# Another queue order for the unit of four heads in the second attention, and memsets before fewer of its maxima

### Which function is being tuned?

```python
def _L1_attn_ref(x, W_kqv, b_kqv, W_proj, b_proj, slopes):
    kqv = x @ W_kqv + b_kqv
    k, q, v = jnp.split(kqv, 3, axis=-1)             # 16 heads of 8
    ...
    attn = jnp.einsum('bqhd,bkhd->bhqk', q, k) * (1.0 / jnp.sqrt(jnp.float32(D)))
    bias = slopes[:, None, None] * jnp.tril(rel)     # rel = j - i
    bias = jnp.where(j > i, NEG_INF, bias)
    attn = jax.nn.softmax(attn + bias[None], axis=-1)
    y = jnp.einsum('bhqk,bkhd->bqhd', attn, v).reshape(b, s, e)
    return y @ W_proj + b_proj
```

### What was edited?

The lists MAXIMA, EXPS and TURNS get another order, and the queues of the three engines in the second attention are rewritten to it. ScalarE and VectorE each copy the same six groups of transposes as before, in another order. The waits of TensorE are now computed from the tiles that a step needs. The memset with its wait stays before seven of the sixteen maxima of a unit and goes from nine.

```diff
-MAXIMA = ((3, 0), (3, 1), (2, 1), (0, 1), (0, 0), (2, 0), (1, 0), (1, 1),
-          (2, 2), (3, 3), (0, 2), (3, 2), (0, 3), (1, 3), (1, 2), (2, 3))
-EXPS = ((3, 0), (0, 0), (2, 1), (2, 0), (2, 2), (1, 1), (0, 1), (3, 3),
-        (0, 2), (3, 1), (0, 3), (1, 0), (3, 2), (1, 3), (2, 3), (1, 2))
-TURNS = ((0, 1), (0, 0), (0, 2), (1, 1), (1, 2), (1, 0), (2, 2), (2, 0), (3, 0), (2, 1), (3, 2), (3, 1))
+MAXIMA = ((0, 1), (3, 1), (2, 0), (3, 0), (2, 1), (1, 0), (1, 1), (0, 0),
+          (3, 3), (3, 2), (2, 3), (1, 2), (0, 2), (1, 3), (2, 2), (0, 3))
+WAITING = ((0, 1), (1, 0), (1, 1), (3, 3), (2, 3), (1, 2), (1, 3))
+EXPS = ((3, 0), (0, 1), (1, 0), (1, 1), (2, 1), (3, 3), (2, 3), (3, 1),
+        (3, 2), (2, 0), (0, 2), (0, 0), (0, 3), (1, 3), (1, 2), (2, 2))
+TURNS = ((0, 1), (1, 0), (0, 2), (0, 0), (1, 2), (1, 1), (2, 0), (2, 2), (3, 0), (2, 1), (3, 1), (3, 2))
+BY_ACT = ((1, 0), (0, 2), (0, 0), (1, 2), (2, 0), (3, 0))
+BY_DVE = ((0, 1), (1, 1), (2, 2), (2, 1), (3, 1), (3, 2))
...
+def max_no(n, *tiles):
+    return 16 * n + 1 + max(MAXIMA.index(t) for t in tiles)
...
 # TensorE, unit n with the transposes of unit m = n - 1 (waits on the new order)
 if run:
     pe.wait_ge(st_ok, 2 * n + 2)
     if n > 0:
-        pe.wait_ge(max_ok, 16 * n - 1)
+        pe.wait_ge(max_ok, max_no(n - 1, (1, 2), (1, 3)))
     scores(n, 3, 0)
...
     if n > 0:
-        pe.wait_ge(max_ok, 16 * n)
+        pe.wait_ge(max_ok, max_no(n - 1, (2, 2), (2, 3), (0, 2), (0, 3)))
     scores(n, 2, 0)
     scores(n, 0, 0)
 if m >= 0:
+    pe.wait_ge(exp_ok, exp_no(m, (1, 0), (2, 0), (3, 0)))
+    if m > 0:
+        pe.wait_ge(td_ok, dve_no(m - 1, 3, 1))
+    turn(m, 0, 1)
+    pe.wait_ge(exp_ok, exp_no(m, (0, 1), (1, 1), (2, 1), (3, 1)))
+    if m > 0:
+        pe.wait_ge(td_ok, dve_no(m - 1, 3, 2))
+    turn(m, 1, 0)
+    pe.wait_ge(td_ok, dve_no(m, 0, 1))
     turn(m, 0, 2)
...
 if m >= 1:
     back(m - 1)
...
+turn(m, 0, 0); turn(m, 1, 2); scores(n, 1, 0); project(n + 1, 0)
...
+turn(m, 1, 1); turn(m, 2, 0); scores(n, 3, 1); turn(m, 2, 2); turn(m, 3, 0)
+project(n + 1, 1); turn(m, 2, 1); scores(n, 2, 1); scores(n, 0, 1); scores(n, 1, 1)
+turn(m, 3, 1); turn(m, 3, 2); mix(m, 0); mix(m, 1)
 if more:
     pe.wait_ge(st_ok, 2 * n + 4)
 if n % G4 == 0 and run:
     values(n // G4)
...
 if m >= 0:
-    pe.wait_ge(td_ok, 6 * m + 5)
-    mix(m, 1)
-    pe.wait_ge(td_ok, 6 * m + 6)
+    pe.wait_ge(td_ok, dve_no(m, 3, 2))
     mix(m, 2)
     mix(m, 3)
...
 # VectorE: maximum
-dve.wait_ge(s_ok, 12 * n + no + a % 2)
-nc.vector.memset(tick[:, 4 * a + i:4 * a + i + 1], 0.0)
+if (i, a) in WAITING:
+    dve.wait_ge(s_ok, 12 * n + no + a % 2)
+    nc.vector.memset(tick[:, 4 * a + i:4 * a + i + 1], 0.0)
 nc.vector.tensor_tensor_reduce(...)
...
 # VectorE's new queue: max = maximum(n, ...), copy = turned(m, ...)
+max 0,1; max 3,1; copy 0,1; max 2,0; max 3,0; divide(m - 1); max 2,1; max 1,0; max 1,1; max 0,0
+copy 1,1; stack(n + 1, 0); copy 2,2; max 3,3; max 3,2; copy 2,1; max 2,3; copy 3,1
+stack(n + 1, 1); max 1,2; copy 3,2; max 0,2; max 1,3; max 2,2; max 0,3; add
...
 # ScalarE's new queue: exp = exponential(n, ...), copy = turned(m, ...)
+take(m - 1); copy 1,0; copy 0,2; exp 3,0; copy 0,0; copy 1,2; exp 0,1; low(n + 1, 0); copy 2,0; exp 1,0
+copy 3,0; exp 1,1; exp 2,1; low(n + 1, 1); exp 3,3; exp 2,3; exp 3,1; exp 3,2; exp 2,0
+values or take_divided; exp 0,2; exp 0,0; exp 0,3; exp 1,3; exp 1,2; exp 2,2
```

More of the change, by code:

```diff
@@ L955, in bank_of, with exp_no, act_no, dve_no @@
                     return {3: (ps[a % 2], 0), 2: (ps[2 + a % 2], 0), 0: (ps[2 + a % 2], 384), 1: (ps[a % 2], 0)}[i]
+                def max_no(n, *tiles):
+                    return 16 * n + 1 + max(MAXIMA.index(t) for t in tiles)
+                def exp_no(n, *tiles):
+                    return 16 * n + 1 + max(EXPS.index(t) for t in tiles)
+                def act_no(n, a, j):
+                    return 6 * n + 1 + BY_ACT.index((a, j))
+                def dve_no(n, a, j):
+                    return 6 * n + 1 + BY_DVE.index((a, j))
                 with nc.Block() as block:
@@ L1049, in _ @@
                             if m >= 0:
-                                pe.wait_ge(td_ok, 6 * m + 1)
+                                pe.wait_ge(exp_ok, exp_no(m, (1, 0), (2, 0), (3, 0)))
[7 more added lines that the diff above has]
+                                pe.wait_ge(td_ok, dve_no(m, 0, 1))
                                 turn(m, 0, 2)
-                            if run:
-                                pe.wait_ge(max_ok, 16 * n + 2)
-                                scores(n, 1, 0)
                             if n % G4 == 1:
@@ L1063, in _ @@
                             if m >= 0:
[L1064 to L1067, removed]
+                                pe.wait_ge(exp_ok, exp_no(m, (0, 0)))
+                                pe.wait_ge(ta_ok, act_no(m, 1, 0))
+                                turn(m, 0, 0)
+                                pe.wait_ge(ta_ok, act_no(m, 0, 2))
                                 turn(m, 1, 2)
+                            if run:
+                                pe.wait_ge(max_ok, max_no(n, (3, 0), (3, 1)))
+                                scores(n, 1, 0)
                             if more:
@@ L1073, in _ @@
                             if m >= 0:
[L1074 to L1078, removed]
+                                pe.wait_ge(ta_ok, act_no(m, 0, 0))
+                                turn(m, 1, 1)
+                                pe.wait_ge(exp_ok, exp_no(m, (0, 2), (1, 2), (2, 2), (3, 2)))
+                                pe.wait_ge(ta_ok, act_no(m, 1, 2))
+                                turn(m, 2, 0)
                             if run:
[L1080 to L1083, removed]
+                                pe.wait_ge(max_ok, max_no(n, (1, 0), (1, 1)))
                                 scores(n, 3, 1)
                             if m >= 0:
-                                pe.wait_ge(ta_ok, 6 * m + 4)
-                                turn(m, 2, 0)
-                                pe.wait_ge(td_ok, 6 * m + 3)
+                                pe.wait_ge(td_ok, dve_no(m, 1, 1))
+                                turn(m, 2, 2)
+                                pe.wait_ge(ta_ok, act_no(m, 2, 0))
                                 turn(m, 3, 0)
-                                pe.wait_ge(ta_ok, 6 * m + 5)
-                                turn(m, 2, 1)
                             if more:
@@ L1095, in _ @@
                             if m >= 0:
-                                pe.wait_ge(ta_ok, 6 * m + 6)
+                                pe.wait_ge(td_ok, dve_no(m, 2, 2))
+                                turn(m, 2, 1)
+                            if run:
+                                pe.wait_ge(max_ok, max_no(n, (2, 0), (2, 1), (0, 0), (0, 1)))
+                                scores(n, 2, 1)
+                                scores(n, 0, 1)
+                                pe.wait_ge(max_ok, max_no(n, (3, 2), (3, 3)))
+                                scores(n, 1, 1)
+                            if m >= 0:
+                                pe.wait_ge(ta_ok, act_no(m, 3, 0))
+                                turn(m, 3, 1)
+                                pe.wait_ge(td_ok, dve_no(m, 2, 1))
                                 turn(m, 3, 2)
-                                pe.wait_ge(td_ok, 6 * m + 4)
-                                turn(m, 3, 1)
                                 pe.wait_ge(vs_ok, m // G4 + 1)
@@ L1103, in _ @@
                                 mix(m, 0)
-                            if run:
-                                pe.wait_ge(max_ok, 16 * n + 12)
-                                scores(n, 1, 1)
+                                pe.wait_ge(td_ok, dve_no(m, 3, 1))
+                                mix(m, 1)
                             if more:
@@ L1166, in _ @@
                             if m >= 0:
-                                turned(m, 0, 0)
+                                turned(m, 1, 0)
                                 turned(m, 0, 2)
@@ L1170, in _ @@
                                 exponential(n, 3, 0)
-                                exponential(n, 0, 0)
                             if m >= 0:
+                                turned(m, 0, 0)
                                 turned(m, 1, 2)
                             if run:
-                                exponential(n, 2, 1)
+                                exponential(n, 0, 1)
                             if more:
@@ L1178, in _ @@
                             if m >= 0:
-                                turned(m, 1, 0)
+                                turned(m, 2, 0)
                             if run:
-                                exponential(n, 2, 0)
+                                exponential(n, 1, 0)
                             if m >= 0:
-                                turned(m, 2, 0)
                                 turned(m, 3, 0)
                             if run:
```

(58 more changed lines are left out.)

### Where does the old version spend its time?

The page is one execution under the profiler, slowest core; times in us unless marked ns, Lnnn a source line. Parts: engine busy times, 40 slices in busy tenths (PEclk is TensorE's granted clock), DMA queues, the critical chain, the costliest instruction groups (busy, mean ns, idle before and its releaser), DMA issues. The chain is left out here.

```text
span 1922.0 us, 32078 instructions
## 1 busy us (share of the span) xinstructions
PE 1509.9 (79%) x10754; PEld 1114.0 (58%) x10754; DVE 1293.5 (67%) x5272; ACT 1030.5 (54%) x2452; POOL 659.0 (34%) x779
## 2 busy tenths in 40 slices
PE   6649999999999999876416951799999999641595
PEld 5526676676767667565316940566666666431595
DVE  6567777777777777564733538688888888574352
ACT  2317767767676676521102410698988898510241
POOL 1035545455454555410563641000000000046465
PEclk9859999999999999988657985699999999955798
DMA  8220000000000000001012531000000000101252
GB/s 183 74 65 1 1 2 1 1 1 2 1 1 2 1 1 1 1 13 44 30 53 70 118 47 30 1 1 1 2 2 1 2 1 1 45 26 53 68 121 29
DMA packets 75632, 52.86 MB, mean 28 GB/s; under 512 B 6408, under 2 KB 69642, under 8 KB 75472
## 3 DMA queue, kind: packets, MB, share of 16 engines
q1 hardware_dynamic: 59856, 40.62, 7.6%
q0 software_dynamic: 15616, 10.23, 3.8%
HBM read 28.25 MB, written 26.26 MB: 28 GB/s over the span
## 5 line engine op out<-in xcount | busy, mean ns | idle before, releaser
L539 POOL TENSOR_TENSOR a0prob<-a0prob,a0inv 128x512 f32<-128x512 f32 (+3 forms) x512 | 349.9, 720 | 331.4 <-DVE a0inv L743 331.4
L687 ACT ACTIVATE a0prob<-a0prob,a0nm 128x512 f32<-128x512 f32 (+3 forms) x512 | 281.7, 553 | 34.8 <-DVE a0nm L736 34.7
L1138 ACT ACTIVATE a1prob<-a1prob,a1nm 128x256 f32<-128x256 f32 (+3 forms) x512 | 248.9, 553 | 5.6 <-DVE a1nm L1224 5.6
L1224 DVE CUSTOM_DVE_ANT_0 a1prob<-a1ps,a1bias 128x512 f32<-128x512 f32 (+3 forms) x512 | 229.8, 486 | 24.3 <-issue 24.2
L736 DVE CUSTOM_DVE_ANT_0 a0prob<-a0ps,a0bias 128x512 f32<-128x512 f32 (+3 forms) x512 | 231.2, 482 | 1.4 <-issue 1.0
L994 PE MATMUL a1pt<-ident,a1prob 128*128 128x128 f32 x1280 | 188.3, 282 | 27.8 <-DVE a1PT L1233 19.3
L581 PE MATMUL a0pt<-ident,a0prob 128*128 128x128 f32 x1280 | 180.6, 280 | 5.8 <-POOL a0prob L539 5.1
L994 PEld LDWEIGHTS a1pt<-ident,a1prob 128*128 128x128 f32 x1280 | 142.9, 142 | 72.5 <-DVE a1PT L1233 26.7
L581 PEld LDWEIGHTS a0pt<-ident,a0prob 128*128 128x128 f32 x1280 | 140.6, 141 | 49.3 <-POOL a0prob L539 18.5
L1361 POOL MEMSET m2wg<- 128x128 f32 x1 | 0.2, 204 | 475.3 <-POOLq L72 475.3
L589 PE MATMUL a0pm<-a0PT,a0V 128*64 128x512 f32 (+3 forms) x1024 | 157.9, 445 | 0.0
(11 more groups left out here) (371 smaller groups left out, 3479.5 us busy)
## 6 DMA issues: line engine op xcount, KB each, us to landing
m1w<-in_W SPq DMA_DIRECT2D x24, 256.0 KB, 3.7
m2w<-in_W SPq DMA_DIRECT2D x24, 256.0 KB, 3.7
slots<-blank SPq DMA_DIRECT2D x16, 330.0 KB, 8.0
m1in<-slots SPq DMA_DIRECT2D x8, 330.0 KB, 3.6
m2in<-slots SPq DMA_DIRECT2D x8, 330.0 KB, 3.5
skew<-a0rows SPq DMA_DIRECT2D x1, 2056.0 KB, 9.8
x<-in_x SPq DMA_DIRECT2D x4, 512.0 KB, 6.1
a0bias<-skew SPq DMA_DIRECT2D x1, 2048.0 KB, 8.4
```

Of the source, the lines that this page charges most:

```text
L539: c = nc.gpsimd.tensor_tensor(s, s, inv[n % 2][a][:, i:i + 1].broadcast_to([P, (i + 1) * P]), ALU.mult)
L687: nc.scalar.activation(s, s, ACT.Exp, bias=negmax[n % 2][a][:, i:i + 1], scale=-1.0, accum_out=total[n % 2][a][:, i:i + 1]).then_inc(exp_o ...
L1138: nc.scalar.activation(s, s, ACT.Exp, bias=negmax[n % 2][a][:, i:i + 1], scale=-1.0).then_inc(exp_ok, 1)
L1224: nc.vector.tensor_tensor_reduce(out=prob[n % 2][a][:, START[i]:START[i] + w], in0=bank[:, at:at + w], in1=bias[:, n % G4 * G4 + a, S - w: ...
```

### How long did it take before?

| what | value |
|---|---|
| median of 3 runs | 1927.39 us (1925.1 to 1927.92) |
| profiled execution, its own time | 1923.69 us |
| its span in the trace | 1922.0 us |
| TensorE matmul busy | 1509.9 us (79%) |
| VectorE busy | 1293.5 us (67%) |
| ScalarE busy | 1030.5 us (54%) |
| GpSimd busy | 659.0 us (34%) |
| mean granted TensorE clock | 0.887 |

### What did the forecast say?

It took each of 32 units to be bounded by a ring of short waits, no engine full. Net 0.25 us a unit, 8 us, plus memsets, 3 to 6 us, was put at some 10 us: 1917 us, range 1898 to 1938.

### Did it help?

Run time went down by 0.9%.

| | before | after |
|---|---|---|
| median of 4 runs | 1926.24 us (1924.86 to 1927.92) | 1908.86 us (1907.74 to 1910.46) |
| profiled execution, its own time | 1923.69 us | 1909.6 us |
| its span in the trace | 1922.0 us | 1907.9 us |
| second attention, first projection to the next stage's first memset | 1208.3 to 1672.6, 464.4 us | 1210.0 to 1658.2, 448.1 us |

The ratio is 0.991, with a 95% interval of 0.9893 to 0.9927: 17.4 us faster by the medians. The second attention alone is 16.2 us shorter; its start differs by 1.8 us between the two traces, and what lies ahead of it was not changed.

A forecast was written before the change was run, and what follows sets the result against it.

The forecast's parts named there:

- a ring of short waits: Second attention, a unit of four heads, 13.8 us: no engine is full; each waits briefly for the others.
- VectorE's 1.7 us of waits: Per unit of the second attention: 0.66 us at maxima, 0.52 for transposes, 0.51 ahead of the division; another order can win these.
- The memsets are nearly free: Nine of a unit's sixteen memsets go; counted at 0.01 to 0.02 us each, 3 to 6 us over 288.
- The division comes after one more large maximum: VectorE's wait for the transposes ahead of the division, 0.51 us a unit, should halve: 0.25 us gained.
- The copies come soon after their transposes: Copies of turned blocks in each unit: their wait stays or grows by about 0.1 us.
- The extra work of three units in four: TensorE's new values and output projection, now before the last copy is awaited, are partly hidden: 0.2 us a unit.
- The first maximum waits 0.1 us longer: A unit's first maximum needs the last score block: about 0.75 us of wait, 0.1 us more.
- The rival that the prediction feared: Tightly coupled queues: each later copy costs its engine half a microsecond more, ending near 1936 us; slower had chance 0.28.
- Its 8 us of order: Net gain of the new order in the second attention, without memsets: 0.25 us a unit, 8 us.
- two more waits of 0.52 us: Inside the feared slowdown: two such VectorE waits per unit, put at 16 us, more than the gain.

### Why was the prediction right, and what it mis-sized?

It named faster, 1917 us in a range of 1898 to 1938, and 1908.86 us came, 17.4 us (0.9%) less than before instead of some 10. The main cause of the measured gain: in the old order a relay ran through one PSUM bank, four large groups of transposes of which the last two each waited for the copy of the one ahead, and VectorE waited for its end in the middle of every unit. The new order alternates the groups between the banks and puts enough of VectorE's maxima between them. VectorE's waits fell from 1.69 to 1.12 us a unit while its work stayed at 12.1 us, and the unit fell from 13.84 to 13.26 us.

That the relay held the old order is shown: with two of ScalarE's copies in it shortened by 0.21 us each, the old order took 1915.61 instead of 1923.86 us, and with two copies outside it shortened as much, 1925.32 us. Most of the fall in VectorE's waits is the one at the division, 0.51 us, but while the relay stood that was worth nothing: with the division one maximum later the old order lost this wait and took 1925.61 us against 1925.64 before. How the 17.4 us divide between the relay and the other changes of the three queues is not shown; the shorter copies gave 8 us.

Point by point:

- *No engine is full, and the unit is a ring of short waits; VectorE's 1.7 us of waits are what another order can win.* Right: the fall of those waits, 0.57 us a unit, is nearly the whole gain of 0.58 us. The Trainium skill, Perfetto Trace Analysis, section Identifying the Most-Contended Engine, would take the engine with the highest occupancy first. Among VectorE and ScalarE that is ScalarE, 268 against 262 of 300 us before. This case does not bear it out: with two of ScalarE's copies shortened by 0.21 us each, away from the relay, the old order took 1.0003 of its time.
- *The memsets are nearly free, 3 to 6 us in all.* Right in kind, too much in size: with all nine put back into the new order it took 1909.42 us, 0.6 us more and within the spread of the runs.
- *The division comes after one more large maximum, so half its wait goes, 0.25 us.* Too small, and for the smaller reason: all of its 0.51 us went. VectorE gets to the division only 0.08 us later after the copy ahead of it, while TensorE's transposes for it start 0.51 us sooner, because a block of scores no longer stands ahead of them; the prediction did not count that. The place matters in the new order: with the division one maximum earlier, which also delays that maximum, the kernel took 1934.44 us, 25.6 us more. But the idea behind the step, that a filled wait is a shorter unit, is not general: in the old order the same kind of move took the wait away and gained nothing (ratio 0.9998), because the relay's end stayed 4.7 us behind the division and VectorE waited 0.41 us at an earlier copy instead.
- *The copies come soon after their transposes, so their wait stays or grows by 0.1 us.* This step failed. It fell from 0.52 to 0.32 us. The prediction looked at each copy and its own transposes, and not at the bank that the transposes need: the old order put (1, 1), (1, 0), (2, 0) and (2, 1), the four large groups of the middle, into one bank (head first, then block of keys). Shortening two of ScalarE's copies in that row by 0.21 us each took 0.27 us off a unit of the old order and 0.11 us off one of the new.
- *The extra work of three units in four is partly hidden now, 0.2 us a unit.* Too much: averaged over all four units, the extra work cost 0.51 us a unit over a plain one before and 0.47 us after.
- *The first maximum waits 0.1 us longer.* Right: 0.80 instead of 0.66 us.

With the measured terms the sum is 0.51 + 0.20 - 0.14 + 0.03 (VectorE's busy time), or 0.60 us a unit. That the forecast came near is in part luck: the gain a unit was put 0.26 us too low at the division and 0.30 us too low at the copies, but 0.16 us too high for the extra work and some 0.1 us too high for the memsets. The rival that the prediction feared, that each copy waits half a microsecond longer in the tighter queues, did not come. A part of it was seen when the division was moved one maximum forward in the new order, where the copies waited 0.51 instead of 0.32 us a unit.

Two of the prediction's sums do not come out. Its 8 us of order and 3 to 6 us of memsets are 11 to 14 us and not some 10; and two more waits of 0.52 us in each of 32 units are 33 us and not 16, so that the rival as it was described would end near 1950 us, outside of the stated range.

The Trainium skill, Perfetto Trace Analysis, section Optimization Strategy, says to find the gaps of the engine in question and what each is waiting for, and then to let those dependencies start sooner or end faster. The runs agree with the second half: in the old order, ending the relay's copies faster gained 0.27 us a unit, and filling a gap with other work gained none.

### What carries over to other kernels?

When three engines are each near 90% busy, follow a wait back along the whole chain of buffers before pricing it: in the old order, filling a wait of 0.5 us with other work moved it to a later copy, while shortening two copies of that chain by 0.4 us together took 0.27 us off every unit. With two PSUM banks in turn, look at the size of the groups that fall into each bank and not only at their number; here four large groups one after the other in the same bank went with a relay of write, copy, write, copy (the bank's share alone was not measured). Look also at what TensorE does ahead of a result that another engine waits for: putting one block of scores behind the transposes back let them start 0.5 us sooner. Once such a relay was gone, the place of an operation of VectorE counted for more than its length: the division moved ahead of one maximum brought 0.58 us of wait and cost 0.86 us a unit, with two other engines waiting for the delayed maximum.

### What did the runs show of the hardware?

A memset of one element that carries a semaphore's wait cost VectorE next to nothing where its reduction follows at once. Its record is 0.06 us long, but nine more of them in each of 32 units, 17 us by the records, changed the time by 0.6 us, and VectorE's busy time in 1300 to 1600 us only from 272.92 to 274.40 us, about 0.007 us for each of some 203 memsets. The granted TensorE clock was 1.00, its higher level of 2.4 GHz, from 1300 to 1600 us in every kernel, so none of the differences in this stretch comes from it.
